# A macaron layer on eight cores: the weight loads of the first merges after the last block's transposes, and the merges' evictions ahead of the affines

**Profiler page.** The page is one execution under the profiler, slowest core; times in us unless marked ns, Lnnn a source line. Parts: engine busy times, 40 slices in busy tenths (PEclk is TensorE's granted clock), DMA queues, the critical chain, the costliest instruction groups (busy, mean ns, idle before and its releaser), DMA issues.

```text
span 1118.7 us, 15182 instructions; the slowest of 8 cores (1112.6 to 1118.7 us)
## 1 busy us (share of the span) xinstructions
PE 1047.6 (94%) x5514; PEld 438.9 (39%) x5514; DVE 549.6 (49%) x1011; ACT 537.1 (48%) x646; POOL 196.8 (18%) x189
## 2 busy tenths in 40 slices
PE   3999968899999999898998999999999999999995
PEld 1444423343333333333333444444444444444442
DVE  6478949555545545556367972012030334743511
ACT  2336243356777777876765435333423354332220
POOL 2031404300000001110022317670000000113113
PEclk9899989999999999999999999999999999999998
DMA  8974292552110105750068889952120016032211
GB/s 161 203 205 117 35 192 81 95 132 58 20 20 1 20 7 86 99 75 1 1 174 202 119 109 138 206 108 38 25 52 1 1 38 113 11 104 82 52 55 76
DMA packets 89734, 92.62 MB, mean 83 GB/s; under 512 B 66112, under 2 KB 70336, under 8 KB 88384
## 3 DMA queue, kind: packets, MB, share of 16 engines
q0 software_dynamic: 20112, 52.74, 26.4%
q1 hardware_dynamic: 69552, 38.92, 14.7%
HBM read 91.94 MB, written 16.78 MB: 97 GB/s over the span
## 4 chain that ended last, share of the span: by engine, by line
PE 73%; DVE 14%; issue 4%; ACT 4%; DMA 3%; SPq 1%; POOLq 0%; POOL 0%; DVEq 0%; ACTq 0%
PE ub L900 10%; PE db L1372 10%; PE db L1338 9%; PE db L352 6%; PE sd L1030 6%; PE ct L1065 6%; PE db L378 5%; PE db L366 5%; PE db L1310 4%; PE ub L908 3%; DVE st L417 3%; PE db L1351 3%; PE db L1325 2%; PE ub L948 2%; DMA zTa<-zt 2%
## 5 line engine op out<-in xcount | busy, mean ns | idle before, releaser
L1040 ACT ACTIVATE AT<-sd 128x1024 bf16<-128x1024 f32 (+1 forms) x320 | 267.8, 897 | 97.0 <-PE sd L1030 96.6
L1421 ACT ACTIVATE HM<-db,csts 128x512 bf16<-128x512 f32 x128 | 80.7, 684 | 139.0 <-PE db L1338 139.0
L1372 PE MATMUL db<-HM,f2U 128*128 128x512 bf16 x512 | 120.3, 379 | 1.6 <-ACT HM L1421 1.6
L1338 PE MATMUL db<-P,f1V 128*128 128x512 bf16 x512 | 120.3, 379 | 0.1
L1030 PE MATMUL sd<-Qr,Kr 64*128 64x512 bf16 (+3 forms) x640 | 93.4, 353 | 7.9 <-ACT AT L1040 7.5
L1065 PE MATMUL ct<-AT,VA 128*64 128x512 bf16 (+3 forms) x640 | 90.1, 361 | 3.3 <-DVE AT L1047 3.3
L1372 PEld LDWEIGHTS db<-HM,f2U 128*128 128x128 bf16 x512 | 49.9, 98 | 62.5 <-issue 3.3
L1338 PEld LDWEIGHTS db<-P,f1V 128*128 128x128 bf16 x512 | 50.0, 98 | 60.8 <-issue 0.8
L1513 DVE CAST P<-db 128x1024 bf16<-128x1024 f32 x4 | 4.9, 1224 | 138.3 <-PE db L1372 138.3
L900 PE MATMUL ub<-x1T,Wq 128*128 128x512 bf16 x256 | 67.2, 382 | 2.0 <-DVE tta L406 1.8
L378 PE MATMUL db<-wv,KAa 128*128 128x512 bf16 x256 | 57.7, 387 | 10.4 <-DVE tta L406 9.8
(11 more groups left out here) (155 smaller groups left out, 1332.3 us busy)
## 6 DMA issues: line engine op xcount, KB each, us to landing
S<-xs POOLq DMA_DIRECT2D x32, 512.0 KB, 12.0
xs<-X SPq DMA_DIRECT2D x4, 2048.0 KB, 8.6
x_out<-S SPq DMA_DIRECT2D x16, 512.0 KB, 2.7
wr<-wrT POOLq DMA_DIRECT2D x4, 1024.0 KB, 18.9
X<-x_in SPq DMA_DIRECT2D x2, 2048.0 KB, 14.5
f1V<-fc1V POOLq DMA_DIRECT2D x16, 256.0 KB, 4.8
f2U<-fc2U POOLq DMA_DIRECT2D x32, 128.0 KB, 6.8
X<-x_in SPq DMA_DIRECT2D x4, 512.0 KB, 8.1
```

Source lines behind the costliest of these rows:

```text
L1040: act.activation(c3(AT[q % 4])[:, :, off:TB], c3(SD[q % 2])[:, :, off:TB], AF.Exp, scale=0.125)._wait_ge(a_qk, q + 1).then_inc(a_exp, 1)
L1338: m = pe.matmul(bank[:, TB * e:TB * (e + 1)], f1V[ic // 8][:, 1024 * pc + 128 * (ic % 8):1024 * pc + 128 * (ic % 8 + 1)], P1[b][:, TB * pc ...
L1372: m = pe.matmul(DB[2 + p2 // 2][:, TB * (p2 % 2):TB * (p2 % 2 + 1)], f2U[ic // 8][:, 512 * (ic % 8) + 128 * p2:512 * (ic % 8) + 128 * (p2 ...
L1421: m = act.activation(HM[i % 4][:, TB * e:TB * (e + 1)], DB[job_db[("H", b, i)]][:, TB * e:TB * (e + 1)], AF.Gelu_apprx_tanh, bias=scol("fc ...
```

**Starting point.**

| what | value |
|---|---|
| median of 3 runs | 1122.38 us (1119.45 to 1156.99) |
| the profiled execution | 1120.26 us |
| its span on the slowest core | 1118.7 us (cores: 1112.6 to 1118.7) |
| TensorE busy | 1047.6 us, 94% of the span |
| VectorE busy | 549.6 us, 49% |
| ScalarE busy | 537.1 us, 48% |
| GpSimd busy | 196.8 us, 18% |
| chain that ended last, by engine | PE 73%, DVE 14%, issue 4%, ACT 4%, DMA 3% |

**Reference program.**

```python
# per sequence: x is 2048 tokens x 1024 features
x = x + 0.5 * ffn(layernorm(x))       # feed-forward 1: the change acts here
x = x + attn_and_mlp(layernorm(x))    # attention with low-rank q, k, v; then an MLP
x = x + 0.5 * ffn(layernorm(x))       # the same weights again

def ffn(x):
    x_prev = x shifted by one token
    xr = mu_r * x + (1 - mu_r) * x_prev
    xk = mu_k * x + (1 - mu_k) * x_prev
    r = sigmoid(xr @ W_r)
    k_act = square(relu(xk @ W_k))
    return r * (k_act @ W_v)
```

**Modification.** GpSimd waits for the four transposes of group A of the last block (`d_tr`) before it issues the five weight loads. On VectorE, the affine of block 0 is taken out of the end of the third block's pass, and that of block 1 from its place before the early units; they now stand between the early units' evictions, after the second and the fourth. The affine of block 2 stays behind the early units.

```diff
@@ dve_phase0
             dve_mix_r(dve, F0, f0, b + 1, kv=3)
-            if b == 2:
-                dve_aff1(dve, 0)
         b = NB - 1
...
         dve_rs_b(dve, b - 1)
-        dve_aff1(dve, b - 2)
-        for u in early:
+
+        for i, u in enumerate(early):
             dve_unit(dve, u)
+            if i in (1, 3):
+                dve_aff1(dve, i // 2)
         dve_aff1(dve, b - 1)
@@ pool_phase0
                 if b == 2 and t == 0:
 
                     pool.wait_ge(F0.r, 12)
+                    for k in range(4):
+                        pool.wait_ge(d_tr[k], 16 * (group("A", 3) + 1))
                     pool.dma_start(qVT[:, :], dram["qVT"]).then_inc(d_qV, 16)
                     pool.dma_start(kVTb[:, :], dram["kVTb"]).then_inc(d_kV, 16)
                     pool.dma_start(vVT[:, :], dram["vVT"]).then_inc(d_vV, 16)
```

**Estimate beforehand.** TensorE works through 94% of the span, so only its idle time in the last two blocks of feed-forward 1 could be gained: 9.8 + 5.3 = 15.1 us, 1122.4 - 15.1 = 1107 us, range 1101 to 1117 us.

**Outcome.** New time over old: 0.9862, so faster.

| | before | after |
|---|---|---|
| median of 4 runs | 1122.45 us | 1106.64 us |
| ratio (95% interval) | | 0.9862 (0.9837 to 0.9887) |
| span of the profiled execution, slowest core | 1118.7 us | 1105.9 us |
| TensorE busy | 1047.6 us (94%) | 1045.6 us (95%) |

The kernel is 15.8 us, or 1.4%, faster; 1107 us had been forecast. One of the four runs of each kernel fell into the chip's slower state, with a lower granted clock on one die (1156.99 us before, 1281.71 us after): the medians contain it, the ratio does not.

A forecast was written before the change was run, and what follows sets the result against it.

The forecast's parts named there:

- first term: Feed-forward 1, wait for the fourth block's transposes: freed of the weight loads, they land 13.00 - 3.18 = 9.8 us earlier.
- second term: Fourth block, before the merges: two affines leave VectorE's path to first merge and evictions, 2.66 + 2.67 = 5.3 us.
- path argument: TensorE, nearly full afterwards: both gains, 9.8 + 5.3 = 15.1 us, lie on the path and count in the time.
- feared outcome: Fourth block: transposes slow by themselves (0 of 9.8 us gained), late loads hold first merge over 5.3 us: about 1125 us.

**Why the prediction was right.**

**The main cause.** Of the 15.8 us, the larger part, 8.7 us with GpSimd's wait alone (1112.25 us against 1120.95), comes from taking five weight loads, 256 KB each as they land, out of the way of the fourth block's DMA transposes. With the loads beginning among them, the last transpose landed 11.1 us after its issue (mean of eight cores); without, 3.2 us; with two of the five, 6.7 us. VectorE's mix waits for the transposes, and behind VectorE's evictions and mix waited TensorE's last value product and the next key products. The Trainium skill says, in *DMA: Bandwidth & Descriptors*, section "Issuing engines are not separate DMA queues", that DMAs of the scalar, sync and gpsimd engines all run on the same 16 DMA engines and interleave; the trace agrees as far as it goes, 3.2 us against 11.1 us being the price here. Which part of the shared path holds the transposes no run here separates. The smaller part comes from moving the two affines off VectorE's path to the merges: 7.4 us with that alone (1113.6 us against 1120.95).

**The first term, 9.8 us from the transposes: right in kind, a little large.** The forecast took it that the last transpose would land 9.8 us earlier and that all behind it would move up by as much. The 9.8 us are one row of one core, 13.00 - 3.18 us, and that core had the longest such wait of the eight (10.17 to 13.00 us, mean 11.11). On the mean of the cores the landing came down by 11.11 - 3.18 = 7.9 us. So the step that was mis-sized is the reading of a single core's row as the row of all. The stretch from the third block's first receptance product to the fourth block's first key product nevertheless became 9.0 us shorter, 1.1 us more than the landing: counted from the start of ScalarE's normalization, the last transpose was also issued 0.4 us earlier, and most of the other 0.7 us is probably the value product behind the stop, whose 16 matmuls took 5.25 us on the slowest core at a mean granted clock of 0.67, against 3.5 us for as many after the change. That share was not measured apart.

**The second term, 5.3 us from the two affines: right in place, a little small.** The forecast took the two affines' own lengths, 2.66 and 2.67 us, out of VectorE's path to the merges. The stretch from the fourth block's first receptance product to its first value product became 6.3 us shorter (7.1 us with the affines moved and no wait, at 1113.6 us). On the slowest core it became 6.9 us shorter, and there the account closes: the two idle times fell from 2.76 + 4.29 = 7.05 us to 0.18 + 1.33 = 1.51 us, so by 5.5 us, close to the forecast, and the receptance product behind the query-bias merge took 3.61 us instead of 5.01 us, another 1.4 us. Its line before the change was

```profile
198.21 5.01 PE L366 MATMUL db<-wr,XRa 128*128 128x512 bf16 x16
```

The missing part is thus the clock: the mean granted clock was 0.72 from 197.2 to 203.2 us before, and 1.00 over the same product after. The forecast counted each affine at its own length and left out the slower matmuls behind the idle time. Put back alone ahead of the squares, the first affine cost 2.15 us on the mean (19.86 against 17.71 us), and 2.6 us, about its own 2.66 us, against the six cores that stood at 17.3 us after the change; on the two others the same receptance product still took 5.30 us, at a clock of 0.67. The second affine, which was not run alone, is left with 24.02 - 19.86 = 4.2 us: its own 2.67 us and the slower product.

The two errors, +0.8 us in the first term and -1.0 us in the second, nearly cancel, and part of the closeness of 1107 to 1106.64 us is that luck.

**The path argument held.** The forecast expected both gains in full in the time, since TensorE is nearly full afterwards. The attention's first scores start 15.15 us earlier (mean of eight cores), and the time fell by 15.8 us. The affines, now beside the receptance products, delay nothing that TensorE waits for: the value products follow without a gap.

**The feared outcome did not come.** The slower end, about 1125 us by terms that the forecast did not spell out, supposed transposes that were slow by themselves and weights that came too late. The transposes were not. The collision itself was partly moved rather than removed: the weights now meet the spill of 2 MB and the next transposes. On the slowest core `qVT` took 13.8 us to land instead of 7.2 us, but it started at 151.57 us and so had landed by 165.4 us, 12 us before the first merge at 177.74 us. The transposes into `x1T` between 130 and 176 us took a median of 12.5 us instead of 4.3 us, and their first reader, an affine, came at 186.65 us and did not wait for them.

**What to carry to other kernels.**

Where a chain runs through a DMA, compare its landing time with the same transfer in another round of the loop; a row of 13.00 us beside one of 3.18 us says that something collides there, and the transfer that can wait is found by asking when its bytes are first read. Work with slack that stands in an engine's order ahead of what another engine waits for cost nearly its full length here (2.6 us for an affine of 2.66 us), so put it behind. For the sizes, read more than one core, and add to an idle time of TensorE what its matmuls lose just after it.

**What the runs showed of the hardware.**

Idle time of TensorE cost more than its length: the 16 matmuls behind the stop of 9.84 us took 5.25 us, and a quarter of the 64 that ran through after the change takes 3.5 us. These are windows of the kernel before and of the kernel after, on the slowest core (window, length, busy us of PE, PEld, DVE, ACT and POOL with counts, granted clock, DMA share, GB/s):

```profile
156.00:162.00 6.00, 0.00 (x0) 0.00 (x0) 2.18 (x1) 2.98 (x3) 0.00 (x0) 0.55 1.17 299
162.00:172.00 10.00, 8.46 (x32) 3.51 (x33) 9.93 (x17) 2.61 (x3) 3.79 (x2) 0.76 0.73 191
```

```profile
156.00:162.00 6.00, 4.94 (x24) 2.08 (x22) 5.93 (x8) 0.00 (x0) 2.42 (x2) 1.00 1.19 136
162.00:172.00 10.00, 10.00 (x49) 4.52 (x47) 9.97 (x11) 2.05 (x2) 7.33 (x3) 1.00 1.24 169
```

Before, TensorE ran no matmul from 156 to 162 us, the granted clock fell to 0.55 on the average of that window, close to the lower level of 1.2 GHz, and it was still 0.76 on the average of the next 10 us, when matmuls ran again. After, it stayed at 1.00, the level of 2.4 GHz, through both windows. The Trainium skill, in *TensorE: Matmul & The Clock Gate*, section "What's actually happening", calls the throttled state the default and says that activity releases it; the trace agrees with these two pairs of rows.

The length of one idle time does not tell which product pays. Of the kernel after, all eight cores had 1.3 to 1.5 us of idle time before the query-bias merge; on six the receptance product behind it took 3.61 us, on two 5.30 us at a granted clock of 0.67. On one core of the kernel before, the product behind the first merge's idle time of 2.03 us was the slow one (5.04 us, clock 0.71), and the one behind 2.45 us of idle time at the query-bias merge ran in 3.61 us at 1.00.

The queue that issues the transposes was held as well. On the slowest core before:

```profile
141.56 13.57 SPq L596 DMA_TRANSPOSE zTa<-zt  x4
155.22 0.52 SPq L600 DMA_DIRECT2D xs<-X  x1
```

Its four issues for the fourth block took 13.57 us with the loads beginning among them and 6.12 us without (10.02 to 13.57 us and 5.99 to 6.48 us over the cores), so that what stood behind them on the SyncE queue, the spill, left at 155.22 us before and at 149.25 us after.
